# Gate rows of three stored experts by one transfer, gates transposed a layer sooner, rotation weights moved at tick 5

## The diff under test

Three things move. The selector matmuls are kept for stored experts 0 to 6; the gate rows of 7, 8 and 9 come from DRAM in one transfer that is issued behind that of the first pair, into a part of the buffer of the sixth pair, which now waits until all stored experts are multiplied. The gates are transposed ahead of hidden layer 5 instead of 6 and the first selector matmul comes one layer sooner, so five stored experts instead of four are multiplied ahead of the output loop. The second half of the rotation weights is moved at tick 5 of the first group instead of step 6 of the stretch ahead of it. One wait of VectorE on its own copy goes over another semaphore.

```diff
+PICKED = 7
-GATES_AT = 6
-ROWS_AHEAD = 4
+GATES_AT = 5
+ROWS_AHEAD = 5
...
+        stored_room = k_a[:, 5:5 + STORED - PICKED, :].bitcast(F32)
...
         def sent(e):
 
+            if e < STORED:
+                return stored_room[:, e - PICKED, :], (s["stored_sent"], 16)
             n = (e - STORED) // SENT
...
             for m in front_steps:
                 moves(m - LEAD)
-                if m == 6:
-                    own_weights(1)
                 if m == 10:
                     quad_rows(1)
...
                     moves(TICKS * q + n)
+                    if q == 0 and n == 5:
+                        own_weights(1)
...
                 if n >= len(sent_room):
                     eng.wait_ge(s["fused_gated"], SENT * (n - len(sent_room) + 1))
+                if n == len(sent_room) - 1:
+                    eng.wait_ge(s["stored_gated"], STORED)
                 eng.dma_start(sent_room[at], spill_gate[e:e + SENT, :].partition_broadcast(P)).then_inc(s_sent[at], 16)
+                if n == 0:
+                    eng.dma_start(stored_room, spill_gate[PICKED:STORED, :].partition_broadcast(P)).then_inc(s["stored_sent"], 16)
...
                 hidden(k)
-                if k == STORED:
+                row = k + ROWS_AHEAD - STORED - 4
+                if row == 0:
                     wait("pick_done", 1)
                     wait("gateT_done", 1)
-                if k >= STORED:
-                    gate_row(k - STORED)
+                if row >= 0:
+                    gate_row(row)
...
             for t in range(HELD):
-                if t + ROWS_AHEAD < STORED:
+                if t + ROWS_AHEAD < PICKED:
                     gate_row(t + ROWS_AHEAD)
...
-            eng.tensor_copy(gateT[0:E], gate_rows).then_inc(s["gateT_hi"], 1)
-            wait("gateT_hi", 1)
+            chain(eng.tensor_copy(gateT[0:E], gate_rows))
...
             def stored(e):
                 wait("relu_done", e + 1)
-                wait("gsel_ps", e + 1)
-                eng.tensor_tensor(hidden_of(e), ps_guard[:, e % 2, :], hidden_of(e), ALU.mult)\
+                if e < PICKED:
+                    wait("gsel_ps", e + 1)
+                    gates = ps_guard[:, e % 2, :]
+                else:
+                    gates, here = sent(e)
+                    eng.wait_ge(*here)
+                eng.tensor_tensor(hidden_of(e), gates, hidden_of(e), ALU.mult)\
                     .then_inc(s["stored_gated"], 1)
```

More of the change, by code:

```diff
@@ L267, in build @@
                  "attnT_ps attnT_ready wo_ps bstats bmv bvar brstd z2_ready z2T_ps x2T_ready x2_hi_done "
-                 "x2_lo_done logit_ps esel_done dve_chain gate_ready gateT_ps gateT_hi gateT_done hid_ps "
-                 "relu_done gsel_ps stored_gated fused_gated hid_hi_done hid_lo_done held_hi_done held_lo_done "
+                 "x2_lo_done logit_ps esel_done dve_chain gate_ready gateT_ps gateT_done hid_ps "
+                 "relu_done gsel_ps stored_gated fused_gated stored_sent hid_hi_done hid_lo_done held_hi_done held_lo_done "
                  "gate_rows_done gate_spilled "
```

## The program it belongs to

```python
x2 = _layernorm(src, ln2_g, ln2_b)
sel = jax.nn.sigmoid(x2 @ sel_w)
scores, idx = jax.lax.top_k(sel, K)                       # K = 4 of E = 32
gate = (jax.nn.one_hot(idx, E, dtype=sel.dtype) * scores[..., None]).sum(-2)
h = jax.nn.relu(jnp.einsum('bsd,edh->bseh', x2, keys))    # 128 x 128 per expert
moe_out = jnp.einsum('bseh,ehd,bse->bsd', h, values, gate)
```

## Where the time went without the edit

| | before |
|---|---|
| median of 3 runs | 165.95 us (165.91 to 165.95) |
| profiled execution | 167.47 us, its span 165.7 us on the slowest core |
| spans of the 8 cores | 162.7 to 165.7 us |
| granted TensorE clock | 0.991 to 1.0 of full speed |
| TensorE matmul busy | 156.4 us, 94% of the span |
| VectorE, ScalarE, GpSimd busy | 119.2, 102.9, 101.1 us |

### Profiler output for the unedited kernel

One profiled execution on the slowest core, in us unless ns is written; L12 is line 12 of the kernel. 1 busy time (PEld: TensorE's weight loads), 2 busy tenths in 40 slices (PEclk: granted clock), 3 DMA queues, 4 the chain that ended last, 5 costly groups with the idle time before them and its releaser, 6 DMA issues.

```text
span 165.7 us, 2465 instructions; the slowest of 8 cores (162.7 to 165.7 us)
## 1 busy us (share of the span) xinstructions
PE 156.4 (94%) x783; PEld 108.1 (65%) x783; DVE 119.2 (72%) x238; ACT 102.9 (62%) x196; POOL 101.1 (61%) x90
## 2 busy tenths in 40 slices
PE   6999998699999999999999999999998999999980
PEld 2447774576474756468465637888876888888970
DVE  4539999699596987979682872567467875699153
ACT  3086989598477895778585963536955391486021
POOL 5694767389878775699930330250059999997021
PEclk9999999999999999999999999999999999999999
DMA  5993451623230300313120244000048969000001
GB/s 115 261 277 126 126 163 47 105 75 91 64 103 17 115 0 6 112 25 95 64 91 1 74 122 129 0 0 4 18 96 333 358 246 319 40 4 0 0 0 65
DMA packets 7765, 16.10 MB, mean 97 GB/s; under 512 B 1156, under 2 KB 2632, under 8 KB 7752
## 3 DMA queue, kind: packets, MB, share of 16 engines
q1 hardware_dynamic: 7176, 14.76, 29.6%
q10 hardware_dynamic: 576, 1.18, 2.3%
HBM read 13.58 MB, written 0.85 MB: 87 GB/s over the span
## 4 chain that ended last, share of the span: by engine, by line
PE 85%; DMA 8%; DVE 2%; ACT 2%; issue 1%; POOL 1%; DVEq 0%
PE ps_acc L762 9%; PE ps_score L748 9%; PE ps_score L749 8%; PE ps_guard L704 5%; DMA k_b<-spill_gate 4%; PE ps_turn L704 4%; PE ps_acc L660 3%; PE ps_acc L968 3%; PE ps_acc L965 3%; PE ps_acc L966 3%; DMA u_b<-rowmaxT 2%; PE ps_turn L689 2%; PE ps_guard L886 2%; PE ps_turn L942 2%; PE ps_score L942 2%; PE ps_score L948 2%
## 5 line engine op out<-in xcount | busy, mean ns | idle before, releaser
L1088 DVE TENSOR_REDUCE rowmax<-ps_guard 128x1 f32<-128x512 f32 x34 | 22.8, 683 | 8.5 <-PE ps_guard L704 8.4
L1519 POOL TENSOR_TENSOR u_b<-rot_a,u_a 78x512 fp32r<-78x512 f32 x16 | 20.9, 1304 | 12.4 <-ACT u_a L1333 12.2
L748 PE MATMUL ps_score<-u_a,k_a 128*128 128x512 f32 x56 | 23.0, 411 | 2.0 <-DMA u_b<-rowmaxT 2.0
L1507 POOL TENSOR_TENSOR rot_a<-rot_a,rot_b 128x512 f32<-128x512 f32 x16 | 20.5, 1281 | 5.0 <-DVE rot_b L1084 4.8
L1572 POOL TENSOR_TENSOR u_b<-prob,u_a 128x512 fp32r<-128x512 f32 x12 | 15.2, 1295 | 12.1 <-ACT u_a L1458 12.1
L749 PE MATMUL ps_score<-u_b,k_b 107*128 107x512 f32 x56 | 22.1, 395 | 0.0
L1088 DVE TENSOR_REDUCE rowmax<-ps_turn 128x1 f32<-128x512 f32 x30 | 19.9, 683 | 1.2 <-PE ps_turn L704 1.1
L1404 ACT ACTIVATE prob<-ps_score 128x512 f32<-128x512 f32 x28 | 16.5, 597 | 6.3 <-PE ps_score L749 5.8
L1404 ACT ACTIVATE over_vals<-ps_score 128x512 f32<-128x512 f32 x24 | 14.0, 594 | 7.2 <-PE ps_score L749 7.2
L762 PE MATMUL ps_acc<-prob,vhead 128*32 128x512 f32 x64 | 16.5, 604 | 0.0
L748 PEld LDWEIGHTS ps_score<-u_a,k_a 128*128 128x128 f32 x56 | 10.5, 188 | 8.6 <-issue 4.5
(11 more groups left out here) (268 smaller groups left out, 404.6 us busy)
## 6 DMA issues: line engine op xcount, KB each, us to landing
k_b<-spill_gate SPq DMA_DIRECT2D x6, 512.0 KB, 6.6
k_a<-spill_gate SPq DMA_DIRECT2D x5, 512.0 KB, 9.2
stage<-in_keys SPq DMA_DIRECT2D x8, 256.0 KB, 3.1
stage<-in_values SPq DMA_DIRECT2D x8, 256.0 KB, 2.9
u_b<-u_a SPq DMA_DIRECT2D x8, 112.0 KB
prob<-in_main SPq DMA_DIRECT2D x1, 643.0 KB, 10.2
tables_pack<-in_tables ACTq DMA_DIRECT2D x1, 512.0 KB, 10.3
spill_k<-u_b SPq DMA_DIRECT2D x2, 256.0 KB, 2.2
```

What stands on the lines that cost most here:

```text
L748: mm(o, k_a[:, slot(h), keys_at], u_a[:, slot(h), :], start=True, stop=False)
L1088: eng.tensor_reduce(rowmax[:, n // TICKS, n % TICKS:n % TICKS + 1], work["guard", n][0], X, ALU.max)\
L1507: eng.tensor_tensor(rot_a[:, h % 2, :], rot_a[:, h % 2, :], rot_b[:, h % 2, :], ALU.add)\
L1519: eng.tensor_tensor(u_b[0:D, slot(h), :], rot_a[0:D, h % 2, :], u_a[0:D, slot(h), :].bitcast(F32), ALU.subtract).then_inc(s["u_lo_done"], 1)
```

## On the chip

New time over old: 1.0244, so slower.

The changed kernel took 170.24 us (median of four runs; 170.05 us without the slowest) against 165.93 us for the kernel before beside it: a ratio of 1.0244 (1.0224 to 1.0264), so 2.4% or 4 us slower. The forecast was 165.6 us.

The account below looks back on a forecast made before the run. TensorE, hardly idle from the first hidden layers on, was taken as the bound. Two selector matmuls still ahead return 0.46 us against 0.1 us of new delay, leaving some 0.3 us: 165.6 us, range 165.0 to 166.3.

Parts of the forecast that it names:

- when the three rows land: Transfer behind the first pair: three rows need about 1.8 us, land near 127.4 us; VectorE waits 1 us, TensorE about 0.9.
- The prediction's way to the slower side: Three rows move at half rate, land near 129.2 us; stall grows 1.8 us, to about 167.4 us; chance of slower 0.18.
- Three selector matmuls off TensorE, 0.69 us: Stored experts with transferred gates: each saves one 0.23 us matmul, almost whole; 0.46 us still ahead after the wait.
- Gates a layer sooner: Transpose one layer sooner: gates' copy starts about 0.58 us sooner, first pair lands near 125.5 instead of 126.1 us.
- The rotation weights at tick 5: Rotation weights leave an idle stretch of the queue: counted as nothing, at best some tenths of a us.

## Looking back

### Why the prediction was wrong

**The main cause.** The transfer of the gate rows of stored experts 7 to 9 lands too late, and everything behind it waits. With that transfer not issued and the rest of the change as it is (the three experts multiplied with rows that are there anyway), the kernel took 1.0014 of the time before (0.9996 to 1.0033). With the transfer taken out and selector matmuls for all ten experts, the other two parts kept, it took 0.9978 (0.9957 to 1.0); with the transfer and its rows, in place of three selector matmuls, as the only change, 1.0169 (1.0131 to 1.0206); with all three parts, 1.0244. On the slowest core of the changed kernel VectorE waits 3.17 us for the three rows and TensorE 3.06 us behind it.

**The step that failed: when the three rows land.** The prediction took two neighbouring transfers of two rows, 1.2 us apart, and made 1.8 us for three rows. They landed 2.9 to 4.3 us behind the first pair, and TensorE, forecast to stand 0.9 us, stood up to 3.3 us. The 1.2 us was read rightly (that gap is 1.2 to 1.4 us on all eight cores), but one gap was taken for a rate. In the same trace the next gap, from second to third pair, is 2.3 to 2.9 us on six of the eight cores, and only on two, the inspected one among them, 1.2 to 1.3 us. On core 0 of the kernel before the first three pairs, issued at 117.5, 117.9 and 118.3 us, land at 124.1, 125.3 and 127.6 us:

```profile
DMA to landing us min/median/max: 6.6/7.4/9.3
```

Nor does the first gap always hold: with the gates a layer sooner and no third transfer the second pair, again of two rows, came 2.4 to 3.4 us behind the first on six of 24 cores (three kernels). Before, the slow gap cost nothing, since no engine waited for the third pair. That the three rows fell into it fits their landing, but is not shown. The prediction's way to the slower side, three rows at half rate (3.6 us) with the stall longer by 1.8 us, was thus the ordinary case and not the tail; its 167.4 us was still short, for the reasons below.

Why the transfers are that slow there no run separates. The slowest core moved 273 GB/s at 126 to 128 us with its DMA engines busy 0.97 of the time, and 420 GB/s at 130 to 132 us. The Trainium skill (HBM Reference, Specifications (TRN2)) says that a core streaming alone gets about 425 GB/s and about 358 when both cores of a memory domain stream. The 420 GB/s come near the first figure, though whether the other core was streaming then is not shown; 273 lies under both, so by these figures the sharing by two is not all of it.

**What the three rows do to the transfers behind them.** The prediction counted only the wait for the rows themselves. With the transfer issued but its rows unused the kernel still took 1.0134 of the time before (1.0094 to 1.0174): the second pair of gate rows then landed at 127.5 to 130.3 us instead of 122.5 to 127.3, and the fused expert that needs it waited up to 2.8 us.

**The clock.** The prediction left out what TensorE does after a stop. On core 3, in the trace of the changed kernel:

```profile
125.45 0.39 PE L976 MATMUL ps_acc<-u_b,vals_hi 128*128 128x512 f32 x1
129.09 0.79 PE L950 MATMUL ps_turn<-k_a,keys_hi 128*128 128x512 f32 x1 [3.25 <-DVE tables_pack L1238]
129.68 0.63 PE L951 MATMUL ps_turn<-k_a,keys_lo 128*128 128x512 f32 x1
130.11 0.63 PE L956 MATMUL ps_turn<-k_b,keys_hi 128*128 128x512 f32 x1
...
134.80 0.42 PE L951 MATMUL ps_score<-k_a,keys_lo 128*128 128x512 f32 x1
135.06 0.40 PE L956 MATMUL ps_score<-k_b,keys_hi 128*128 128x512 f32 x1
```

The granted clock is 0.50 from 128 to 134 us, the 1.2 GHz level. From 129.09 to 134.80 us there are 13 steps from one matmul to the next, which take 5.71 us and would take 3.0 at 0.23 us each: 2.7 us lost. With the 3.25 us of waiting that makes 5.95 us, and the stretch of the experts grew by 5.85 us on this core (43.26 to 49.11). Four of the eight cores show the lower clock after the wait; of three cores that waited 2.1 us two do, and they took 46.8 us for the stretch where the third took 45.8. With the transfer and its rows as the only change, two cores waited 2.3 us and kept the full clock, and one waited 2.1 us and fell to 0.50: the length of the wait alone does not tell.

**The slowest of eight.** The prediction followed one core. The waits after are 0 to 3.3 us by core, and the time is that of the worst: the spans run from 163.0 to 168.2 us, where they had run from 162.7 to 165.7. The core it followed was the slowest before mainly by its start: its first score tile begins at 30.3 us, at 27.9 to 29.0 us on the others.

**Three selector matmuls off TensorE, 0.69 us.** The prediction took them to come off almost whole, since TensorE hardly idled, and 0.46 us of them stand in its sum. They came to nothing, for a reason of their own. With three matmuls less and no third transfer (as above) the kernel took 1.0014 of the time before, and the stretch of the experts 43.4 us against 43.2 with all selectors. The multiply with both operands in SBUF took 0.79, 1.18 and 1.18 us on VectorE, where it takes 0.69 with the gates in PSUM, and a GpSimd subtract beside it 1.75 us instead of 1.30. With the same three matmuls less and gates from PSUM again (the last selector row for all three) it took 0.9957 (0.9937 to 0.9977) and the stretch 42.8 us. In the changed kernel the same slow multiply adds to the wait: up to 1.76 us, on core 0, and on two cores it, not the landing, makes most of TensorE's 0.9 us.

The Trainium skill (SBUF — State Buffer, Who interferes with whom) says that a VectorE instruction with two SBUF inputs contends with a GpSimd instruction that reads SBUF, by a lock that the later one waits for. The traces agree: beside a running GpSimd such a multiply ended 0.55 us behind the subtract that ran at its start (1.18 us in all where that one had 0.63 us to go), and in the changed kernel one that began while GpSimd was idle took 0.68 us, with GpSimd's next subtract at 1.60 us instead.

**What was right.** Gates a layer sooner: the copy of the gates came 0.69 us closer behind them (1.84 to 1.15 us). With all selectors kept, VectorE waits for the first pair on one core, where it waited 0.3 to 0.7 us on four before, and the stretch falls from a mean of 43.55 us to 43.32. The rotation weights at tick 5: no effect shows, as forecast (the first score tile at 28.45 us with them at the old place and the transfer added, and at 28.46 at the new one with all selectors, mean of the cores).

### What to carry to other kernels

Before a consumer is moved behind a transfer, read that transfer's landing on every core and in its own place in the queue, not a rate from one gap; and count what stands behind it, both in the queue and in the consumer's instruction order. A wait of TensorE can cost nearly as much again in clock (3.25 us of waiting, 2.7 us of slow matmuls here). When an operand moves from PSUM to SBUF, look at who else reads SBUF: the same VectorE instruction took 1.18 us instead of 0.69 beside GpSimd.

### What was not expected of the hardware

Eight cores with the same program and the same transfers saw the three rows land 2.9 to 4.3 us behind the first pair. On a core whose expert stretch is 43.3 us undisturbed, 3.3 us of waiting turned into 5.85 us of time. And an elementwise multiply of 128x512 on VectorE cost 70% more (1.18 to 0.69 us), at most 1.76 us in the changed kernel, because its second operand came from SBUF while GpSimd ran.
